# Routing work of VectorE moved within the pipeline, two weight subtractions moved from GpSimd to VectorE, six output buffers

### Which function is being tuned?

```python
x = layernorm(x + retention(x, Wk, Wv, Wo, freqs))          # cumsum of v * rotors, times conj(rotors), @ Wo.T
x = layernorm(x + cross(x, ctx, ctx))                       # scores * decay / max(|row sum|, 1) @ ctx
logits = einsum('nh,eh->ne', xt, router_w)                  # 2048 tokens, 8 experts
scores, expert_idx = top_k(softmax(logits), 2)
scores = scores / sum(scores)
h = einsum('nh,ehd->end', xt, up_proj)                      # 256 -> 512
hidden = silu(h[..., :256]) * h[..., 256:]
out_e = einsum('end,edh->enh', hidden, down_proj)           # 256 -> 256
x = layernorm(x + einsum('ne,enh->nh', gate, out_e))
```

### What does the change do?

In steps 4 to 7 the two halves of a group's choice are no longer at places 0 and 2 of one step. They are at a new place 3 (ahead of `rs2` and `shift2`) or in steps without a GpSimd subtraction. The matmuls that count tokens (`place`) move with them, from steps 5 and 7 to step 6 and the later part of step 7. VectorE does the subtraction for experts 6 and 7, in steps 8 and 9 of the pipeline. The first table is counted and listed one step later, and group 2's first choice too. ScalarE takes the absolute row sums ahead of the normalised rows. GpSimd's sends of the first two groups are gathered in steps 6 and 7. The tiles' results have six buffers and six semaphores where they had three.

```diff
@@ constants
-SENDS = {5: ((0, 0), (0, 3)), 6: ((3, 4), (4, 6)), 7: ((6, 7), (7, 9)), 8: ((0, 0), (9, 16))}
 RING = 3
-IDX = 6
+YS = 6
...
-        ys = [x1T[:, 0, :, :].rearrange("p k t -> p (k t)"), x1T[:, 1, :, :].rearrange("p k t -> p (k t)"), x2T[:, 0, :, :].rearrange("p k t -> p (k t)")]
+        ys = [v[:].rearrange("p a k t -> p a (k t)")[:, n, :] for v in (x1T, x2T) for n in range(2)] + [
+            angle[:, n, :] for n in range(2)]
...
-        put_ok = [sem(f"put_ok{s}") for s in range(RING)]
+        put_ok = [sem(f"put_ok{n}") for n in range(YS)]
@@ sync, load_tile
                     if g == 0:
-                        sp.wait_ge(lo_ok, PAIRS)
+                        sp.wait_ge(lo_ok, E - 1)
@@ tensor, step
-                if i in (5, 7):
+                if i == 6:
                     pe.wait_ge(logits_ok, i - 2)
-                    place((i - 5) // 2)
+                    place(0)
...
-                    if i in (5, 7):
-                        pe.wait_ge(place_read, (i - 5) // 2 + 1)
+                    if i == 6:
+                        pe.wait_ge(place_read, 1)
...
                     last.then_inc(y_ok, 1)
+                if i == 7:
+                    pe.wait_ge(vabs_ok, i)
+                    place(1)
...
+                    if i == 7:
+                        pe.wait_ge(place_read, 2)
@@ tensor, tile
+                if k == 0:
+                    pe.wait_ge(lo_ok, E)
@@ vector
+            def low_part(e):
+
+                dve.wait_ge(hi_ok, e + 1)
+                nc.vector.tensor_tensor(w_lo[:, e, :], w_in[e % 2], w_hi[:, e, :].bitcast(F32), ALU.subtract).then_inc(lo_ok, 1)
+
             def at_step(i, place_in_step):
                 where = (i, place_in_step)
-                for g in (0, 1):
-                    if where == (4 + 2 * g, 0):
-                        choose(g, 0)
-                    if where == (4 + 2 * g, 2):
-                        choose(g, 1)
-                        mark(g)
-                    if where == (5 + 2 * g, 0):
-                        destinations(g)
+                if where == (4, 3):
+                    choose(0, 0)
+                if where == (5, 3):
+                    choose(0, 1)
+                    mark(0)
+                if where == (6, 0):
+                    destinations(0)
+                if where == (6, 2):
+                    choose(1, 0)
+                if where == (7, 3):
+                    choose(1, 1)
+                    mark(1)
                 if where == (7, 2):
+                    destinations(1)
+                if where == (8, 0):
+                    low_part(6)
+                if where == (8, 2):
                     dve.wait_ge(zeros_ok, 7)
                     count_tiles(0)
-                if where == (8, 0):
+                if where == (9, 2):
+                    list_tiles(0)
+                    low_part(7)
                     choose(2, 0)
-                if where == (8, 2):
-                    list_tiles(0)
@@ vector, step
                     nc.vector.tensor_tensor(att[:], scores, decay, ALU.mult).then_inc(att_ok, 1)
+                at_step(i, 3)
                 if has(-2):
                     dve.wait_ge(sd2_ok, i - 1)
                     nc.vector.reciprocal(rs2[:], sd2[:]).then_inc(rs2_ok, 1)
@@ scalar, step
                 if has(-2):
                     act.wait_ge(mv2_ok, 2 * i - 2)
                     nc.scalar.activation(sd2[:], mv2[:, :, 1], ACT.Sqrt, bias=eps[:]).then_inc(sd2_ok, 1)
+                if has(-1):
+                    act.wait_ge(sum_ok, i)
+                    nc.scalar.activation(vabs[:], rowsum, ACT.Abs).then_inc(vabs_ok, 1)
+                if has(-2):
                     act.wait_ge(shift2_ok, i - 1)
...
                     last.then_inc(x2_ok, 1)
                 if has(-1):
-                    act.wait_ge(sum_ok, i)
-                    nc.scalar.activation(vabs[:], rowsum, ACT.Abs).then_inc(vabs_ok, 1)
                     act.wait_ge(vinv_ok, i)
@@ scalar, tile
                     act.wait_ge(down_ok, k - 1)
-                    if has(-5):
-                        act.wait_ge(put_ok[s], 16 * ((k - 2) // RING))
+                    if has(-2 - YS):
+                        act.wait_ge(put_ok[s], 16 * ((k - 2) // YS))
@@ gpsimd, step
-                    pool.wait_ge(hi_ok, i + 1)
-                    if i >= 5:
-                        send(*SENDS[i][0])
-                    if has(-2):
-                        pool.wait_ge(x2_ok, i - 1)
-                    nc.gpsimd.tensor_tensor(w_lo[:, bass.ds(i, 1), :].rearrange("p a n -> p (a n)"), w_in[s],
-                                            w_hi[:, bass.ds(i, 1), :].rearrange("p a n -> p (a n)").bitcast(F32),
-                                            ALU.subtract).then_inc(lo_ok, 1)
-                if i == 5:
+                    if i < E - 2:
+                        pool.wait_ge(hi_ok, i + 1)
+                        if has(-2):
+                            pool.wait_ge(x2_ok, i - 1)
+                        nc.gpsimd.tensor_tensor(w_lo[:, i, :], w_in[s], w_hi[:, i, :].bitcast(F32),
+                                                ALU.subtract).then_inc(lo_ok, 1)
+                if i == 6:
                     pool.wait_ge(dest_in, 1)
-                if i >= 5:
-                    send(*SENDS[i][1])
-
-            for i in range(PAIRS + 1):
+                    send(0, 6)
+                if i == 7:
+                    send(6, 16)
+
+            for i in range(PAIRS):
```

More of the change, by code:

```diff
@@ L207, in decoder_block @@
         fill = sb("fill", [P, ROW])
-        put_idx = [sb(f"put_idx{n}", [P, 1], I32) for n in range(IDX)]
+        put_idx = [sb(f"put_idx{n}", [P, 1], I32) for n in range(YS)]
         xs = [keep[:, n * ROW:(n + 1) * ROW] for n in range(XS)]
@@ L387, in _ @@
                 load_tile(k)
-            for s in range(RING):
-                sp.wait_ge(put_ok[s], 16 * (TILES // RING))
+            for n in range(YS):
+                sp.wait_ge(put_ok[n], 16 * len(range(n, TILES, YS)))
             def load_rows(j):
@@ L840, in tile @@
                     if has(-5):
-                        dve.wait_ge(put_ok[(k - 5) % RING], 16 * ((k - 5) // RING) + 16)
-                    nc.vector.scalar_tensor_tensor(put_idx[(k + 1) % IDX][:], row[:, D + 1:D + 2], code[g][:, kk:kk + 1],
+                        dve.wait_ge(put_ok[(k - 5) % YS], 16 * ((k - 5) // YS) + 16)
+                    nc.vector.scalar_tensor_tensor(put_idx[(k + 1) % YS][:], row[:, D + 1:D + 2], code[g][:, kk:kk + 1],
                                                    row[:, D:D + 1], ALU.not_equal, ALU.add).then_inc(put_idx_ok, 1)
@@ L975, in tile @@
                 if has(-2):
-                    s = (k - 2) % RING
+                    s = (k - 2) % YS
                     act.wait_ge(down_ok, k - 1)
-                    if has(-5):
-                        act.wait_ge(put_ok[s], 16 * ((k - 2) // RING))
+                    if has(-2 - YS):
+                        act.wait_ge(put_ok[s], 16 * ((k - 2) // YS))
                     nc.scalar.activation(ys[s], p_down[k % DOWN], ACT.Copy).then_inc(ys_ok, 1)
@@ L1066, in tile @@
                     nc.gpsimd.indirect_dma_start(
-                        y_dram, bass.IndirectOffsetOnAxis(ap=put_idx[(k - 2) % IDX][:], axis=0),
+                        y_dram, bass.IndirectOffsetOnAxis(ap=put_idx[(k - 2) % YS][:], axis=0),
                         ys[s], None, bounds_check=TOPK * N - 1, oob_is_err=False).then_inc(put_ok[s], 16)
```

### What does the profiler show before the change?

How to read it: one execution, slowest core, us unless ns; L and a number is a source line. 1 busy time by engine, 2 the same in 40 slices (tenths; PEclk the granted TensorE clock), 3 DMA queues, 4 the chain that set the end, 5 groups by cost and what they waited for, 6 DMA issues and landing times.

```text
span 271.1 us, 4994 instructions
## 1 busy us (share of the span) xinstructions
PE 204.3 (75%) x1264; PEld 178.4 (66%) x1264; DVE 172.4 (64%) x541; ACT 119.8 (44%) x296; POOL 118.2 (44%) x110
## 2 busy tenths in 40 slices
PE   7677899868975995887896889999999999400000
PEld 7566798758864895885685777888888888300000
DVE  5866877878788868443887644555555454209992
ACT  2432364433532331343453444544544544733764
POOL 1066155251578357500577675343342443524330
PEclk9899999997999688897999999999999999955555
DMA  7963545723282002231333575433223321088224
GB/s 220 394 236 115 191 163 192 268 80 155 76 277 78 20 23 92 86 80 39 97 119 120 191 236 141 140 95 116 81 87 103 89 72 60 10 291 324 82 77 155
DMA packets 20297, 37.06 MB, mean 137 GB/s; under 512 B 3245, under 2 KB 11696, under 8 KB 20272
## 3 DMA queue, kind: packets, MB, share of 16 engines
q1 hardware_dynamic: 16864, 28.33, 32.0%
q0 software_dynamic: 3408, 8.43, 9.1%
HBM read 25.04 MB, written 12.62 MB: 139 GB/s over the span
## 4 chain that ended last, share of the span: by engine, by line
PE 52%; DVE 29%; issue 7%; ACT 4%; DMA 4%; SPq 2%; DVEq 1%; POOL 0%; ACTq 0%; POOLq 0%
PE p_c L546 11%; PE p_v L546 6%; PE p_c L457 4%; PE p_s L546 4%; PE p_a L546 4%; PE p_v L441 4%; DVE keep L888 3%; PE p_v L414 3%; PE p_y L570 3%; DVE ties L689 3%; PE p_s L484 3%; PE p_y L502 3%; PE p_t L583 2%; DVE st L899 2%; DMA keep<-rows_dram 2%
## 5 line engine op out<-in xcount | busy, mean ns | idle before, releaser
L1032 POOL DMA_INDIRECT rows_dram<-x_rows,dest_idx x32 | 31.6, 986 | 25.3 <-DVEq L719 16.6
L1066 POOL DMA_INDIRECT y_dram<-x1T,put_idx x26 | 25.3, 973 | 32.4 <-ACT x1T L980 24.6
L546 PE MATMUL p_c<-w_hi,parts 128*128 x104 | 34.8, 415 | 0.0
L1049 POOL TENSOR_TENSOR w_lo<-keep,w_hi 128x1536 fp32r<-128x1536 f32 x8 | 27.6, 3454 | 14.1 <-ACT x_rows L938 14.1
L838 DVE TENSOR_TENSOR parts<-p_y,parts 128x256 fp32r<-128x256 f32 x39 | 16.5, 424 | 21.9 <-ACT parts L963 21.1
L1042 POOL TENSOR_TENSOR space<-back 128x512 f32<-128x512 f32 x8 | 10.2, 1273 | 34.5 <-DVE back L793 34.5
L457 PE MATMUL p_c<-const,space 128*128 128x128 f32 x128 | 18.5, 305 | 8.6 <-DVE space L663 8.6
L457 PEld LDWEIGHTS p_c<-const,space 128*128 128x128 f32 x128 | 17.2, 214 | 9.3 <-DVE space L663 6.6
L849 DVE TENSOR_TENSOR cs<-p_c,cs 128x256 f32<-128x256 f32 x26 | 11.0, 424 | 17.8 <-ACT cs L969 17.6
L570 PE MATMUL p_y<-const,keep 128*128 128x128 f32 x78 | 15.7, 283 | 8.3 <-DVE parts L838 4.4
L969 ACT ACTIVATE cs<-p_c 128x256 f32<-128x256 f32 x26 | 10.0, 385 | 25.6 <-PE p_c L546 25.6
(11 more groups left out here) (152 smaller groups left out, 512.4 us busy)
## 6 DMA issues: line engine op xcount, KB each, us to landing
keep<-in_weights SPq DMA_DIRECT2D x8, 768.0 KB, 5.5
keep<-rows_dram SPq DMA_DIRECT2D x39, 129.0 KB, 2.2
w_hi<-y_dram SPq DMA_DIRECT2D x8, 512.0 KB, 4.7
space<-in_xT SPq DMA_DIRECT2D x8, 256.0 KB, 3.2
keep<-in_x SPq DMA_DIRECT2D x8, 256.0 KB, 3.7
space<-in_ctxT SPq DMA_DIRECT2D x8, 256.0 KB, 3.2
space<-in_ctxt SPq DMA_DIRECT2D x8, 256.0 KB, 2.7
out<-x_rows SPq DMA_DIRECT2D x8, 256.0 KB, 2.4
```

Of the source, the lines that this page charges most:

```text
L546: last = nc.tensor.matmul(dst, lhs[:, k, :], w[:].rearrange("p e n -> p (e n)")[:, bass.ds(start + col + k * width, width)], start=(n == 0 ...
L1032: nc.gpsimd.indirect_dma_start(rows_dram, bass.IndirectOffsetOnAxis(ap=dest_idx[:, c, b:b + 1], axis=0), x2_rows[:, b, :], None, bounds_ch ...
L1049: nc.gpsimd.tensor_tensor(w_lo[:, bass.ds(i, 1), :].rearrange("p a n -> p (a n)"), w_in[s], w_hi[:, bass.ds(i, 1), :].rearrange("p a n -> ...
L1066: nc.gpsimd.indirect_dma_start(y_dram, bass.IndirectOffsetOnAxis(ap=put_idx[(k - 2) % IDX][:], axis=0), ys[s], None, bounds_check=TOPK * N ...
```

### How fast was the old version?

| | before |
|---|---|
| median of 3 runs | 271.96 us (270.6 to 272.52) |
| the profiled execution's own time | 272.9 us |
| its span in the trace | 271.1 us |
| busy share: TensorE / VectorE / ScalarE / GpSimd | 75% / 64% / 44% / 44% |
| chain that ended last, by engine | PE 52%, DVE 29%, issue 7%, ACT 4%, DMA 4% |
| granted TensorE clock, 80 to 100 us / 160 to 220 us | 0.83 / 1.00 |

### Did it help?

The kernel now needs 4.5% less time.

The changed kernel took 259.62 us (median of 4 runs, 257.73 to 260.40) against 271.72 us (4 runs) for the kernel before on the same chip. The ratio is 0.9547, with a 95% interval of 0.9485 to 0.9610, so it is about 12 us faster. The predicted 263.3 us has the sign right, but the time lies 0.4 us under the range of 260.0 to 267.0 us. Ratios leave out runs more than 1.5% above the fastest of their kernel; the traces of two kernels further down, the kernel before with only the row sums early and the kernel before with the subtraction in thirds, come from such runs.

A forecast was written before the change was run, and what follows sets the result against it. The prediction took VectorE to bound steps 4 to 7, though it priced the row sums with TensorE as the limit. Its sum was 272.0 - 9.7 - 1 + 1 + 1 = 263.3 us, range 260.0 to 267.0.

The forecast's parts named there:

- the earlier row sums: Steps 4 to 7: should spare VectorE a wait of about 1 us per step, counted as 1 us in all.
- the count's own work: First table's count: the prediction's sum has no term for moving its work, only for stalls of four routing instructions.
- a stall that comes back: Choice at place 3 delays GpSimd's subtraction into the next normalisation, so a little stall returns: 1 us slower.
- The stalls, 9.7 us: Steps 4 to 7: four small VectorE routing instructions no longer wait out GpSimd's subtraction, 10.48 - 4 x 0.2 = 9.7 us saved.
- The first tile 1 us later: Ahead of the first tile: second moved subtraction, tile list and choice make about 5 us against 4.16 us of waiting.
- Six buffers, nothing: Tile results: six buffers bring nothing that can be counted, since the tile stage is TensorE's.
- The tile stage unchanged: Tile stage: TensorE's, so the sum has no term for a change in its length.

### Why the kernel was faster, and the prediction too cautious

**The main cause.** The gain comes from VectorE no longer standing still behind GpSimd. Four small routing instructions took 10.5 us together in the kernel before and take about 0.8 us now: 9.7 us of the 12.5 us between the two spans. All four ended with an instruction of GpSimd, in its timeline of the kernel before:

```profile
55.38 3.44 POOL L1049 TENSOR_TENSOR w_lo<-keep,w_hi 128x1536 fp32r<-128x1536 f32 x1 [3.05 <-ACT x_rows L938]
...
77.68 1.29 POOL L1042 TENSOR_TENSOR space<-back 128x512 f32<-128x512 f32 x1
...
97.81 3.46 POOL L1049 TENSOR_TENSOR w_lo<-keep,w_hi 128x1536 fp32r<-128x1536 f32 x1 [2.75 <-ACT x_rows L938]
```

These end at 58.82, 78.97 and 101.27 us, the subtraction in between (from 81.88 us) at 85.35 us, and the four VectorE instructions at 58.87, 79.04, 85.41 and 101.31 us. The second of the four, 1.24 us long, waited for GpSimd's addition of the rotated halves and not for a subtraction; the prediction put all four down to the subtraction, and its sum is the same either way. With one of the removed collisions restored, by giving the last two subtractions back to GpSimd, one instruction took 3.42 us instead of 0.19 us and its step grew by 3.22 us. Steps 4 and 5, in which GpSimd subtracts in both kernels, took 9.9 and 10.6 us in both, so there the new place of the choice is enough; no run puts the choice of these steps back alone. That the hold is by instruction was shown in the kernel before with each subtraction cut in three: one wait of 3 us became three of about 1 us.

The Trainium skill, page "SBUF — State Buffer", section "Who interferes with whom", states the rule: whichever of the two engines issues first keeps the shared pair of ports for its whole instruction, and a VectorE instruction with two SBUF inputs (against a GpSimd instruction that reads SBUF), or a `tensor_scalar` in a 2-port mode, is one that contends, while `tensor_reduce` never does. The traces agree on which instructions wait: `ties` of the choice (two inputs, 3.06 us) and `part` of the count (a `tensor_scalar` on 128x8 elements, 3.13 us) waited, while in the kernel before a `tensor_reduce` took its usual 0.17 us at 82.16 us, inside the subtraction that began at 81.88 us and held the next instruction, `ties`, for 3.03 us.

**The step that failed.** The prediction took the stalls off and then priced badly what else a step bound by VectorE gains or loses. It put the earlier row sums at 1 us, where they were worth 2.3 us; it put the count's own work at nothing, where its move was worth 1.4 us; and it added 1 us for a stall that comes back, where none came back. These three make 3.7 us, as much as lies between 263.3 and 259.62 us. The other misses, listed below, cancelled each other nearly to nothing in the traces, and that was luck.

Point by point:

- **The stalls, 9.7 us: right.** With everything but the earlier row sums in place, the stretch from VectorE's residual sum `r1 = p_y + x` in step 2 (pair 2) to that in step 7 (pair 7) fell by 11.3 us, from 65.88 to 54.56 us. The 9.7 us and the next point make 11.1 us of it.
- **The count of the first table: left out.** The prediction took away only the stall of the count's first instruction in step 7. The seven small instructions themselves, 1.4 us, also left that step, for step 8, where VectorE has idle time. With the count put back into step 7 the residual sum of pair 7 came 1.3 us later and the kernel's median was 1.0 us higher, a difference within the intervals.
- **The earlier row sums, "1 us in all": mis-sized.** With only them undone, the same stretch was 2.3 us longer (54.56 against 52.30 us). The prediction said that VectorE bounds steps 4 to 7 and then priced this term as if TensorE did. (In step 5 TensorE did: the chain of the kernel before runs over TensorE alone from 61.7 to 75.3 us.) The full sum of the waits, about 4.4 us in those steps, would have been wrong the other way. And the term depends on the first one: in the kernel before, with the row sums early and nothing else changed, the ratio was 1.0005 (0.9965 to 1.0045), and the stalls moved to later instructions.
- **A stall that comes back, 1 us: did not happen.** The fear was that the choice at its new place delays the subtraction into the next normalisation. In the kernel after, nothing that VectorE runs behind the choice of steps 4 and 5 is caught; the normalisation, which starts 0.25 us before the subtraction's recorded end in step 4, takes its usual 0.74 us.
- **The first tile 1 us later: right as far as it went.** The reason given was the second subtraction that VectorE takes on ahead of it, estimated at 1.75 to 2.05 us; it took 1.76 us. From the decay product of step 8 to the first tile's low part it took 14.53 us, where it was 13.02 us, so 1.5 us. But the half step ahead of that, from the residual sum of pair 7, became 1.44 us shorter (5.99 against 7.43 us), which no term had. In the traced execution of the kernel before TensorE waited 3.16 us there, behind the stalled count, and its clock then fell. The chain of that kernel, then that of the kernel after, for the same matmuls:

```profile
105.89 0.66 PE p_t L466 x4
106.55 1.61 PE p_v L414 x8
108.16 1.72 PE p_s L484 x8
```

```profile
91.88 0.44 PE p_t L466 x4
92.32 0.89 PE p_v L414 x8
93.21 0.97 PE p_s L484 x8
```

  The granted clock was 0.57 from 106 to 110 us before, a mix of its two levels of 1.2 and 2.4 GHz, and 1.00 from 88 to 95.5 us after. This is not a fixed price of the stall. In the kernel before with only the row sums early, and in the one with the subtraction in thirds, TensorE waited 2.91 and 3.05 us at the same place, the clock stayed at 1.00, and the half step took 6.05 and 5.98 us. Behind the stalls of steps 4 and 6 the clock did fall in all three kernels that have them (in the kernel before to 0.54 and 0.61 between 62 and 66 us, and to 0.50 from 90 to 96 us), while in the changed kernel and in the one with only the row sums late it was 1.00 all the way from pair 2 to pair 7. So a stall on VectorE can be paid for twice, as idle time and as slower matmuls behind it; no run prices the second part.
- **Six buffers, nothing: right.** With three the kernel took 258.88 us, and the intervals overlap.
- **The tile stage unchanged: missed by 2.65 us in the traces.** It took 113.7 us against 111.0 us. TensorE's idle time in it is nearly the same (9.0 and 8.8 us), but its clock is not; the stretches of the kernel after, with the clock as the third number from the right:

```profile
136.00:140.00 4.00, 4.00 (x17) 3.50 (x16) 2.69 (x10) 1.53 (x4) 0.97 (x2) 0.57 0.64 191
140.00:150.00 10.00, 9.42 (x59) 7.96 (x57) 5.65 (x20) 4.97 (x15) 7.58 (x8) 1.00 0.59 187
150.00:160.00 10.00, 8.18 (x40) 7.15 (x41) 3.20 (x10) 3.37 (x10) 3.91 (x5) 0.83 0.51 147
```

  0.57 over 4 us and 0.83 over 10 us are 1.7 us of full speed lost each, 3.4 us in all, enough for the difference. Both follow waits of over 2 us for rows (2.71 and 2.11 us). The kernel before waited 2.42 us in the same way and kept its clock, as did the kernel with the row sums late (2.95 us of waiting, 111.6 us for the stage). In the six other kernels the stage took between 111.6 and 112.9 us, so the two kernels compared here are the lowest and the highest of eight traces. Whether the change itself lengthens the stage is therefore not shown, and why the dips come and go is not settled.

The account in the traces: 0.7 us up to pair 2, 13.6 us from there to pair 7, -0.1 us to the first tile, -2.65 us in the tile stage and 0.9 us in the last one make 12.5 us. The prediction had 8.7 us. It missed 1.4 us of count, 1.3 us of row sums, 1 us of a stall that did not come, 1.4 us in the half step of step 8, and 0.7 and 0.9 us at the two ends of the kernel, which no run explains; the 2.65 us of the tile stage and 0.5 us on the way to the first tile went the other way and brought the result back to the edge of the range.

### What carries over to other kernels?

Look for VectorE instructions much longer than others of their shape, and lay the GpSimd instructions beside them: place small work with two SBUF operands where GpSimd computes nothing, or move the long GpSimd instruction; cutting it up brought nothing here. Once an engine is found to bound a step, price everything on it in that step whole at first, its waits and the work that leaves, and then ask which other engine takes over. An edit that lets such work start sooner may be worth nothing as long as the collision behind it stays.

### What did the runs show of the hardware?

The collision goes the other way too. In the kernel after, VectorE's own subtraction runs from 92.56 us (1.73 us long), and the send that GpSimd starts 0.18 us behind it takes 2.40 us:

```profile
91.42 1.01 POOL L1055 DMA_INDIRECT rows_dram<-x_rows,dest_idx  x1 [0.30 <-issue]
92.74 2.40 POOL L1055 DMA_INDIRECT rows_dram<-x_rows,dest_idx  x1 [0.30 <-issue]
95.44 0.97 POOL L1055 DMA_INDIRECT rows_dram<-x_rows,dest_idx  x1 [0.30 <-issue]
```

In three variants of it (row sums late, three buffers, count in step 7) the send 0.18 us behind that subtraction took 2.39 to 2.40 us as well, against the usual 0.97 us. In the variant with no subtraction on VectorE no send took over 1.15 us. So an indirect DMA that GpSimd issues right behind the start of this VectorE instruction, which has two SBUF operands, waits for it. The Trainium skill, page "SBUF — State Buffer", section "Who interferes with whom", says that a probe did not see a `tensor_tensor` stall a DMA that GpSimd issues, and infers that it leaves descriptor generation alone; here the send was held in four of four traces, and the measurement decides.

The size of the VectorE instruction does not decide whether it waits, only its kind and its operands. Of the small ones, `part` on 128x8 elements waited 3.13 us, and in the kernel before with the subtraction in thirds `vmax`, a `tensor_scalar` on 128x2 elements with a single SBUF input, started with the first third at 83.70 us and took 1.30 us where it usually takes 0.17 us. A residual sum of 128x512 elements, which reads PSUM and SBUF, ran from 57.03 us inside the subtraction of 55.26 to 58.71 us in the kernel after and took its usual 0.66 us, and a `reciprocal` on 128x2 elements took its usual 0.17 us at 82.08 us, inside the subtraction that began at 81.88 us in the kernel before.
